# Expert numbers of eight blocks in one word: TensorE loads a packed word and shifts, in place of one load per block and use

## The chip, the core and the metric

The kernel runs on one core of a Trainium2 chip. The metric is the device time of one launch in microseconds. A core has five engines that each run their own list of instructions in order and wait for each other by semaphores: TensorE (PE, matrix products; its weight loads are shown apart as PEld), VectorE (DVE), ScalarE (ACT), GpSimd (POOL) and SyncE (SP, here used to start transfers). An engine's list also holds instructions that no arithmetic unit sees: loads of a number from on-chip memory into a register, arithmetic on registers, waits. They are done by the engine's sequencer; the profile marks those of TensorE with PEldq and does not count them as busy.

## The reference

Four layers follow each other on 4096 tokens (2 sequences of 2048) of 256 numbers, each as `x = x + layer(layernorm(x))`: a linear attention with cumulative gates, a dense feed-forward layer (256 to 1024 to 256), a gated linear attention with 4 heads, and a layer of experts. Only the last bears on the change:

```python
scores = sigmoid(x @ router_weight.T)                       # 8 experts
masked = ...                                                # the better of 2 groups of 4
topk_idx = top_k(masked, 2)[1]                              # 2 experts for each token
topk_w = take_along_axis(scores, topk_idx); topk_w /= topk_w.sum(-1) + 1e-20
y_e = (silu(x @ w_gate[e]) * (x @ w_up[e])) @ w_down[e]     # 256 -> 128 -> 256
out = sum over the token's two experts of weight * y_e  +  shared expert
```

## The kernel before

All work is cut into 8 units of 512 tokens. The first rounds run the first attention of unit u+1 beside the dense layer of unit u; then come rounds in which the second attention (kind `l1`, letter `a` in the tables of order) of unit u+1 runs beside the routing and the shared expert (kind `moe`, letter `b`) of unit u. Every engine's list is written out by hand as a string of steps per round (`ORDER`, tables `l1s`, `l1e`, `l1o`, `tail`): the text order of a string is the order on that engine.

The routed experts do not run unit by unit. Two units form a pair q (four pairs). For each pair GpSimd scatters every token's row twice into a buffer in main memory, sorted by expert and padded so that each run of 128 rows, a block, belongs to one expert. A pair has at most 23 blocks, worked on in 12 steps of two blocks (the last step has one). These are the steps that the tables call `k` (and `K` for the last pair in `tail`):

- `L` on SP: load the two blocks' rows (`blk_x`). `S` on SP: store the two blocks' results (`rows_out`).
- `X` on PE: transpose the two blocks. ACT then makes the high part `blk_xh`, DVE the low part `blk_xl` (a float32 product is done as three products of a rounded part and a rest, `mm3`, lines 305 to 307).
- `G` on PE: gate and up projection, two blocks of six matmuls with 256 columns. ACT and DVE then make silu(gate) times up (`blk_s`; on ACT the three passes of lines 1112, 1114 and 1116).
- `H` on PE: transpose `blk_s`; ACT makes `blk_hh`, DVE `blk_hl`.
- `Y` on PE: down projection, two blocks of three matmuls. ACT copies it out (`hfull`, line 1428).

In steady state PE's order is `H(i) G(i+1) Y(i) X(i+2)`, ACT's is `G(i+1) Y(i) X(i+2) H(i+1)`. X, G, H and Y share a ring of three PSUM banks (`psB`), with the semaphores `full_B0..2` and `free_B0..2`. In the rounds `l1e` and `l1o` (pairs 0 to 2) these steps stand between those of the second attention; in `tail` the rest of pair 2 and the whole of pair 3 stand almost alone, and after them GpSimd gathers the results of the last pair and adds them to the output.

Which expert a block belongs to is known only at run time. DVE works it out per pair in `table_dve` (lines 1261 to 1272) from the counts of tokens per expert, on one partition, in 24 columns: `eb` is the expert of each block. It leaves two rows of whole numbers in `tab`: row 0 is the expert times `EXPERT` (768 columns), the place of the expert's weights in `mh` and `ml`; row 1 is the block's first row in the sorted buffer. SP loads a number of row 1 for each transfer (line 1354). PE loads a number of row 0 for each block in `G` (line 1377) and again for each block in `Y` (line 1391), 92 times each:

```python
v = pe.value_load(tab[0:1, q % 2, 0, b:b + 1], min_val=0, max_val=(NE - 1) * EXPERT)
```

In the built program one such line is a TENSOR_LOAD, a fused register instruction and an assertion of the bounds; then, for each of the matmul triples that use `v`, a fused register instruction makes the address in `mh` and a register addition the one in `ml`.

Of the kernel before, what the change touches and what calls it, by code (L numbers as in the profile page):

```python
# [33 lines left out]
def layout(parts):  # L34
    at, out = 0, {}
    for name, cols in parts:
# [8 lines left out]
                      ("w1", KT * F1), ("w2", NF * D)])  # L45
GU, EXPERT = 2 * IE, KT * 2 * IE + D
# [9 lines left out]
                      ("block", 24)])  # L56
# [15 lines left out]

SLOTS = 2 * UT
NBLOCK = (2 * SLOTS + NE * (P - 1)) // P
NSTEP = (NBLOCK + 1) // 2


ROWS = (NE - 1) * SLOTS + (NBLOCK - SLOTS // P) * P


def step_blocks(i):
    return [b for b in (2 * i, 2 * i + 1) if b < NBLOCK]


def step_dmas(q, i):

    same = [j for j in range(NSTEP) if j % 2 == i % 2]
    return q * sum(len(step_blocks(j)) for j in same) + sum(len(step_blocks(j)) for j in same if j <= i)
# [11 lines left out]
    "blk": ["X0", "G0", "X1"]  # L100
           + [x for i in range(NSTEP - 2) for x in (f"H{i}", f"G{i + 1}", f"Y{i}", f"X{i + 2}")]
           + [f"H{NSTEP - 2}", f"G{NSTEP - 1}", f"Y{NSTEP - 2}", f"H{NSTEP - 1}", f"Y{NSTEP - 1}"],
}
RING = {"l0": 2, "l1": 2, "ffn": 3, "moe": 2, "blk": 3}
RING_NAME = {"l0": "A", "l1": "C", "ffn": "B", "moe": "F", "blk": "B"}
# [12 lines left out]
def build(nc, x, wm1, wm2, wg, wgk, small, scratch, rows_in, rows_out, out):  # L118
# [5 lines left out]
    with ctx:  # L124
# [74 lines left out]
        tab = sb("tab", [1, 2, 2, 24], i32)  # L199
# [49 lines left out]
        class Use:  # L249
# [3 lines left out]
            def __init__(self, kind, u, name):  # L253
                n, names = RING[kind], USES[kind]
                i = names.index(name)
                before = NU * len(USES["ffn"]) // n if kind == "blk" else 0
                self.n = before + u * (len(names) // n) + i // n
# [806 lines left out]
        def moe_pe(pe, U, s):  # L1064
# [24 lines left out]
            elif s == "ps":  # L1089
# [3 lines left out]
                pe.matmul(use.ps[:, 0:(NT + 1) * NE], col("one", 1).to_broadcast([P, P]), flat(pre[:, u % 2, :, :]),  # L1093
# [51 lines left out]
        ROUTE = (26, 27)  # L1145
        PLACE = (6, 7)

        def route_dve(dve, u):
# [4 lines left out]
            n = [u // 2 * sum(ROUTE) + u % 2 * ROUTE[0]]  # L1153
# [36 lines left out]
            q, r = u // 2, u % 2  # L1190
# [24 lines left out]
            assert n[0] == u // 2 * sum(ROUTE) + (sum(ROUTE) if r else ROUTE[0]), n[0]  # L1215
# [3 lines left out]
        def slots_dve(dve, u):  # L1219

            q, r = u // 2, u % 2
            use = Use("moe", u, "ps")
            use.filled(dve)
            if r:
                dve.tensor_copy(counts, use.ps[0:1, NT * NE:(NT + 1) * NE]).then_inc(S("moe_cnt"), 1)
# [12 lines left out]
        TAB = 9  # L1238

        def table_dve(dve, q):  # L1240
# [16 lines left out]
            if q >= 2:  # L1257
                Use("blk", q - 2, f"Y{NSTEP - 1}").filled(dve)
                for i in range(2):
                    dve.wait_ge(S(f"yst{i}"), 16 * step_dmas(q - 2, NSTEP - 2 + i))  # L1260
# [10 lines left out]
            dve.tensor_scalar(tab[:, q % 2, 0, :], eb, float(EXPERT), None, ALU.mult).then_inc(S("moe_tab"), 1)  # L1271
            dve.scalar_tensor_tensor(out=tab[:, q % 2, 1, :], in0=eb, scalar=float(SLOTS), in1=at_, op0=ALU.mult,
                                     op1=ALU.add).then_inc(S("moe_tab"), 1)
            assert n[0] == (q + 1) * TAB

        def moe_dve(dve, U, s):
# [20 lines left out]
            elif s == "tab" and u % 2:  # L1297
                table_dve(dve, u // 2)
# [7 lines left out]
        def moe_pool(pool, U, s):  # L1306
# [4 lines left out]
            elif s[:-1] == "scat":  # L1311
                j = int(s[-1])
                pool.wait_ge(S("moe_slot"), u + 1)
                if j == 0:
                    pool.wait_ge(S("clear"), 16 * 2 * (NU - 2))
                    if u >= 4:
                        for i in (NSTEP - 2, NSTEP - 1):
                            Use("blk", u // 2 - 2, f"X{i}").filled(pool)
                for k in range(2):
                    index = slot[:, u // 2 % 3, u % 2, k, j:j + 1]  # L1320
# [18 lines left out]
        def blk_sp(sp, U, s):  # L1339
# [9 lines left out]
            else:  # L1349
                if i == 0 and q >= 2:  # L1350
                    sp.wait_ge(S("comb"), 2 * NT * (q - 1))
# [542 lines left out]
```

## Time and profile before

| | |
|---|---|
| median of three runs | 1223.58 us (1221.12 to 1225.96) |
| the profiled execution | 1225.25 us, of which the span from the first to the last instruction is 1223.5 us |
| PE busy | 991.8 us, 81% of the span, 7028 matmuls |
| DVE, ACT, POOL busy | 764.6, 504.3, 431.3 us |
| mean granted clock of TensorE | 0.888 |

The share of busy time is an average. The page's 40 slices of 30.6 us show three stretches: up to slice 23 both attentions with the dense layer and the first routing; from there the rounds with the routed experts; in the last slices PE falls to 7 tenths and then, in the last one, to nothing, while POOL ends the work. "Idle before" is the time in which an engine did nothing just ahead of an instruction, with the instruction that ended it; where it ends by "issue", no other engine was late. A matmul's end is modelled, and matmuls overlap: the start-to-start distance of two rows tells more than their length.

### The profile page before, as it was taken

How to read it: one execution, taken by the hardware profiler on the slowest of the kernel's cores; microseconds unless marked ns; L12 is line 12 of the kernel's file. 1: busy time of each engine (PE TensorE's matmuls, PEld its weight loads, DVE VectorE, ACT ScalarE, POOL GpSimd, SP SyncE). 2: the span in 40 equal slices, each digit the busy share in tenths (PEclk: the TensorE clock that was granted, in tenths of full speed). 3: DMA queues.
4: the chain of work that ended last, by engine and by line, in shares of the span. 5: the costliest groups of instructions: out<-in, count | busy, mean ns of one | idle time of the engine just before them, and what ended most of it. 6: DMA issues, size and time to landing. Idle time of an engine off the chain costs nothing. (4 is left out here: it accounts for less than half of the span.)

```text
span 1223.5 us, 20702 instructions
## 1 busy us (share of the span) xinstructions
PE 991.8 (81%) x7028; PEld 775.5 (63%) x7028; DVE 764.6 (62%) x1637; ACT 504.3 (41%) x903; POOL 431.3 (35%) x395
## 2 busy tenths in 40 slices
PE   5689999999999999796777789898889898777740
PEld 4366767676757576674666667776677686656530
DVE  4885757575757664645566687676877778742332
ACT  4363535353535353472414154354435453433420
POOL 1224242424151515061242414044652455432226
PEclk9899999999999999797778799798788989976775
DMA  3160706070606000310010122114342143433435
GB/s 139 62 224 2 241 2 232 3 241 2 241 2 232 2 36 2 103 45 21 17 52 18 52 70 95 61 49 138 86 131 57 57 121 87 125 126 111 101 82 99
DMA packets 83396, 109.01 MB, mean 89 GB/s; under 512 B 6880, under 2 KB 71264, under 8 KB 83296
## 3 DMA queue, kind: packets, MB, share of 16 engines
q1 hardware_dynamic: 72544, 86.71, 21.3%
q0 software_dynamic: 10752, 20.98, 7.2%
q8 instruction: 61, 1.00, 0.3%
q14 instruction: 39, 0.32, 0.1%
HBM read 37.41 MB, written 70.25 MB: 88 GB/s over the span
## 5 line engine op out<-in xcount | busy, mean ns | idle before, releaser
L763 POOL TENSOR_TENSOR hl<-hfull,hh 128x512 fp32r<-128x512 f32 x64 | 82.0, 1283 | 89.7 <-ACT hh L735 89.6
L667 DVE TENSOR_TENSOR am<-psA,sm 128x1024 f32<-128x1024 f32 x64 | 76.6, 1217 | 57.5 <-PE psA L532 51.6
L305 PE MATMUL psB<-mh,blk_xh 128*128 x184 | 67.6, 367 | 37.3 <-DVE blk_xl L1438 23.9
L758 POOL TENSOR_TENSOR x<-x,sm 128x1024 f32<-128x1024 f32 x8 | 22.4, 2805 | 212.3 <-DVE xn_b L358 212.3
L688 POOL TENSOR_TENSOR qx<-qp,sm 128x512 f32<-128x512 f32 x64 | 66.2, 1041 | 58.0 <-DVE qp L649 34.0
L305 PEld LDWEIGHTS psB<-mh,blk_xh 128*128 128x128 f32 x184 | 42.8, 232 | 51.4 <-issue 50.7
L305 PE MATMUL psB<-mh,hh 128*128 128x256 f32 x256 | 72.8, 284 | 0.0
L1321 POOL DMA_INDIRECT rows_in<-xn_moe,slot x64 | 63.5, 992 | 22.3 <-issue 17.3
L307 PE MATMUL psB<-mh,hl 128*128 128x256 f32 x256 | 71.2, 278 | 0.0
L306 PE MATMUL psB<-ml,hh 128*128 128x256 f32 x256 | 71.2, 278 | 0.0
L305 PE MATMUL psB<-xh_b,mh 128*128 128x512 f32 x128 | 53.9, 421 | 16.9 <-DVE xl_b L417 16.9
L730 ACT ACTIVATE hfull<-psB,sm 128x512 f32<-128x512 f32 x64 | 43.8, 685 | 57.2 <-PE psB L307 35.6
L1112 ACT ACTIVATE blk_s<-psB 128x256 f32<-128x256 f32 (+1 forms) x48 | 18.0, 374 | 119.4 <-PE psB L307 119.4
L1030 POOL TENSOR_TENSOR vgap<-vgap,sm 128x1024 f32<-128x1024 f32 x8 | 17.1, 2142 | 138.3 <-ACT qx L921 138.3
L532 PE MATMUL psA<-qx,kf 64*128 64x512 f32 x256 | 65.5, 629 | 0.0
L1444 DVE TENSOR_TENSOR blk_s<-blk_s,psB 128x256 f32<-128x256 f32 (+1 forms) x48 | 19.5, 407 | 69.9 <-ACT blk_s L1116 69.9
L307 PE MATMUL psB<-mh,blk_xl 128*128 x184 | 60.8, 331 | 0.0
L306 PE MATMUL psB<-ml,blk_xh 128*128 x184 | 60.8, 331 | 0.0
L305 PEld LDWEIGHTS psB<-mh,hh 128*128 128x128 f32 x256 | 48.0, 187 | 6.7 <-issue 6.7
L1058 POOL TENSOR_TENSOR t<-t,vgap 128x512 f32<-128x512 f32 x16 | 21.2, 1327 | 87.7 <-DVE t L1008 87.7
L307 PE MATMUL psB<-xh_b,ml 128*128 128x512 f32 x128 | 51.5, 402 | 0.0
L306 PE MATMUL psB<-xl_b,mh 128*128 128x512 f32 x128 | 51.2, 400 | 0.0
(322 smaller groups left out, 3227.8 us busy)
## 6 DMA issues: line engine op xcount, KB each, us to landing
rows_in<-zero_rows SPq DMA_DIRECT2D x4, 3072.0 KB, 12.3
rows_out<-zero_rows SPq DMA_DIRECT2D x4, 3072.0 KB, 20.7
blk_x<-rows_in SPq DMA_DIRECT2D x92, 128.0 KB, 2.1
rows_out<-hfull SPq DMA_DIRECT2D x92, 128.0 KB, 1.7
rows_in<-zero_rows SPq DMA_DIRECT2D x2, 2944.0 KB, 11.5
rows_out<-zero_rows SPq DMA_DIRECT2D x2, 2944.0 KB, 19.3
x<-in_x SPq DMA_DIRECT2D x8, 512.0 KB, 4.1
between<-x SPq DMA_DIRECT2D x8, 512.0 KB, 2.7
```

Of the source, the lines that this page charges most:

```text
L305: pe.matmul(psum, wh, xh, start=first, stop=False, skip_group_check=True)
L306: pe.matmul(psum, wh, xl, start=False, stop=False, skip_group_check=True)
L307: return pe.matmul(psum, wl, xh, start=False, stop=last, skip_group_check=True)
L532: last = pe.matmul(use.ps[:, g, :], kf[rows, hf, c * P:(c + 1) * P], qx[rows, c % 2, :], start=True, stop=True)
L667: dve.tensor_tensor(am[:, 2 * (c % 2):2 * (c % 2) + 2, :].rearrange("p g (h t) -> p (g h) t", h=4), use.ps.rearrange("p g (h t) -> p (g h) ...
L688: pool.tensor_tensor(heads(qx[:, c % 2, :]), bc(qp0[:, hf, c * P:(c + 1) * P], 1, [P, 4, P]), bc(col("hm16", 4), 2, [P, 4, P]), ALU.mult). ...
L730: act.activation(hfull[:, j % 2, :], use.ps, ACT.Gelu, bias=col("b1", NF)[:, j:j + 1])\
L758: pool.tensor_tensor(x1[:, p, :, :], x1[:, p, :, :], bc(col("b2", D), 1, [P, NT, D]), ALU.add)\
L763: pool.tensor_tensor(hl[:, j, :], hfull[:, j % 2, :], hh[:, j, :], ALU.subtract)\
L1058: pool.tensor_tensor(o, o, gate1[:, 2 * i:2 * i + 2, :], ALU.mult).then_inc(S("l1_on"), 1)
L1321: pool.indirect_dma_start(rows_in[u // 2 % 2], bass.IndirectOffsetOnAxis(ap=index, axis=0), moe_xn[j], None).then_inc(S("scat"), 16)
L1444: dve.tensor_tensor(to, to, gu[:, :, 0:IE], ALU.mult).then_inc(S("blk_g"), 1)
```

## The change

`tab` keeps the row of places for SP in its first 24 columns. In place of the 24 weight offsets, three columns follow: each holds the expert numbers of eight blocks, three bits for each, made as a sum of `eb` times a new constant `octal` (1, 8, 64, ... 8 to the 7th, three times over). PE loads one such word when it first comes to one of its eight blocks, keeps it in a register, and takes a block's expert from it by a shift, a mask and a multiplication. The three words of four pairs make 12 loads. The same edit turns the fixed numbers of steps into lists per pair (`GROUPS`, `NSTEP`, `block_uses`, `ROUNDS`), with the same values, so that on ACT, POOL and SP the order of instructions and waits is the one of before (the constants tile `sm` alone grows, from 1122 to 1146 columns).

```diff
@@ table_dve @@
-            dve.tensor_scalar(tab[:, q % 2, 0, :], eb, float(EXPERT), None, ALU.mult).then_inc(S("moe_tab"), 1)
-            dve.scalar_tensor_tensor(out=tab[:, q % 2, 1, :], in0=eb, scalar=float(SLOTS), in1=at_, op0=ALU.mult,
+            dve.scalar_tensor_tensor(out=tab[:, q % 2, 0:24], in0=eb, scalar=float(SLOTS), in1=at_, op0=ALU.mult,
                                      op1=ALU.add).then_inc(S("moe_tab"), 1)
+            dve.wait_ge(S("moe_tab"), 2 * q + 1)
+            link(dve.tensor_tensor(st, eb, col("octal", 24, 1), ALU.mult))
+            link(dve.tensor_reduce(at_[:, 0:3], st.rearrange("p (a b) -> p a b", b=8), axis=AX.X, op=ALU.add))
+            dve.tensor_copy(tab[:, q % 2, 24:27], at_[:, 0:3]).then_inc(S("moe_tab"), 1)
@@ blk_sp @@
-                v = sp.value_load(tab[0:1, q % 2, 1, b:b + 1], min_val=0, max_val=ROWS - P)
+                v = sp.value_load(tab[0:1, q % 2, b:b + 1], min_val=0, max_val=ROWS - P)
...
+        experts = {}
+
+        def expert(pe, q, b):
+
+            if (q, b // 8) not in experts:
+                experts[q, b // 8] = pe.value_load(tab[0:1, q % 2, 24 + b // 8:25 + b // 8], min_val=0,
+                                                   max_val=8 ** 8 - 1)
+            return (experts[q, b // 8] >> (3 * (b % 8)) & (NE - 1)) * EXPERT
@@ blk_pe, G and Y @@
-                    v = pe.value_load(tab[0:1, q % 2, 0, b:b + 1], min_val=0, max_val=(NE - 1) * EXPERT)
+                    v = expert(pe, q, b)
@@ the constants @@
+        "octal": np.broadcast_to((8 ** (np.arange(24) % 8)).astype(f32), (P, 24))})
```

On PE, step `G1` of pair 0, first block, before; `free_B1` and `free_B2` say that `blk_xl` is made and the bank is free, and the wait stands on the load:

```order
L1377 TENSOR_LOAD tab [waits free_B2,free_B1]
L1377 ISA x2
L305 ISA
L305 MATMUL psB<-mh,blk_xh 128x256
L306 REGISTER_ALU
L306 MATMUL psB<-ml,blk_xh 128x256
L307 MATMUL psB<-mh,blk_xl 128x256
```

The same place now (its lines are lower by nine in the changed file, since the helper moved):

```order
L314 REGISTER_ALU [waits free_B2,free_B1]
L314 REGISTER_ALU
L314 ISA
L314 MATMUL psB<-mh,blk_xh 128x256
L315 REGISTER_ALU
L315 MATMUL psB<-ml,blk_xh 128x256
L316 MATMUL psB<-mh,blk_xl 128x256
```

The load, the fused instruction and the assertion are gone; a shift and a mask stand in their place, and the wait stands on the shift. Next, on PE, the first block of step `Y0` of pair 0, before; the waits are for `blk_hl` and the bank:

```order
L1391 TENSOR_LOAD tab [waits free_B0,free_B2]
L1391 ISA x2
L305 ISA
L305 MATMUL psB<-mh,blk_hh 128x256
L306 REGISTER_ALU
L306 MATMUL psB<-ml,blk_hh 128x256
L307 MATMUL psB<-mh,blk_hl 128x256
```

And now:

```order
L314 ISA [waits free_B0,free_B2]
L314 MATMUL psB<-mh,blk_hh 128x256
L315 REGISTER_ALU
L315 MATMUL psB<-ml,blk_hh 128x256
L316 MATMUL psB<-mh,blk_hl 128x256
```

In `Y` nothing is left but the address: the expert's offset is still in a register from `G`. Third, on DVE, the end of the table, before:

```order
L1269 TENSOR_TENSOR t<-sm,t 1x24 [waits moe_tb]
L1270 TENSOR_SCALAR t<-t 1x24 [waits moe_tb]
L1271 TENSOR_SCALAR tab<-t 1x24 [waits moe_tb]
L1272 SCALAR_TENSOR_TENSOR tab<-t 1x24
L1015 TENSOR_TENSOR ol<-psA,oh 128x512 [waits l1_oh] x2
```

And now:

```order
L1278 TENSOR_SCALAR t<-t 1x24 [waits moe_tb]
L1279 SCALAR_TENSOR_TENSOR tab<-t 1x24 [waits moe_tb]
L1282 TENSOR_TENSOR t<-t,sm 1x24 [waits moe_tab]
L1283 TENSOR_REDUCE t<-t 1x3 [waits moe_tb]
L1284 CAST tab<-t 1x3 [waits moe_tb]
L1024 TENSOR_TENSOR ol<-psA,oh 128x512 [waits l1_oh] x2
```

One small operation is gone and three that wait for each other are new, before DVE goes on to the attention's `ol`. Over the whole program PE has 12 TENSOR_LOADs where it had 184, 300 fused and assertion instructions where it had 644, and 448 register operations where it had 276; its 5618 matmul instructions (a transpose of a float32 tile is one) and their waits are in the same order.

## Rows read from the trace of the kernel before

**Rows 1.** Stretches: busy us of PE, PEld, DVE, ACT, POOL; granted clock; DMA share; GB/s.
```profile
700.00:1056.00 356.00, 308.46 (x1740) 258.79 (x1738) 266.57 (x690) 164.99 (x358) 151.62 (x135) 0.89 0.31 93
1056.00:1184.00 128.00, 90.49 (x448) 74.59 (x448) 50.53 (x142) 47.63 (x110) 32.14 (x32) 0.76 0.38 102
1184.00:1223.50 39.50, 0.23 (x2) 0.00 (x0) 6.97 (x16) 0.39 (x1) 24.73 (x26) 0.50 0.47 93
```
**Rows 2.** Sequencer instructions by line: ns min/median/max, first and last start.
```profile
L1377 PEldq TENSOR_LOAD <-tab x92: 295/302/618, 713.1 to 1177.0; - x92
L1377 PEldq FUSED_REGOPS  x92: 151/151/165, 713.6 to 1177.4; - x92
L1377 PEldq SEQ_ASSERT  x92: 18/18/24, 713.9 to 1177.6; - x92
L305 PEldq FUSED_REGOPS  x276: 46/46/46, 713.9 to 1183.1; - x138
L306 PEldq ALU_OP  x276: 32/32/42, 714.1 to 1183.2; - x138
```
**Rows 3.** One load of line 1377 alone, and line 305 just behind it.
```profile
L1377 PEldq TENSOR_LOAD <-tab x1: 299/299/299, 1105.7 to 1105.7; - x1
L305 PE MATMUL psB<-mh,blk_xh x1: 577/577/577, 1106.4 to 1106.4; 128*128 x1
```
**Rows 4.** Chain of waits, one step of pair 3: start us, us, what.
```profile
1163.27 0.88 issue
1164.15 0.38 PE psB L305
...
1165.12 0.40 issue
...
1166.50 0.30 issue
...
1167.42 0.27 issue
...
1170.17 1.20 issue
```
**Rows 5.** Timeline, PE, same step: two triples of `G` and the load between them.
```profile
1164.72 0.28 PE L306 MATMUL psB<-ml,blk_xh 128*128 x1
1164.84 0.28 PE L307 MATMUL psB<-mh,blk_xl 128*128 x1
1165.52 0.39 PE L305 MATMUL psB<-mh,blk_xh 128*128 x1 [0.40 <-issue]
```
**Rows 6.** Timeline, ACT: the copy of `Y` in that step, and in an earlier one.
```profile
1126.04 0.60 ACT L1428 ACTIVATE hfull<-psB 128x512 f32<-128x512 f32 x1 [0.32 <-PE psB L307]
1168.35 0.60 ACT L1428 ACTIVATE hfull<-psB 128x512 f32<-128x512 f32 x1 [0.53 <-PE psB L307]
```
**Rows 7.** Timeline, PE at the lower clock: end of `G`, start of `Y`.
```profile
722.42 0.41 PE L307 MATMUL psB<-mh,blk_xl 128*128 x1
722.64 0.41 PE L305 MATMUL psB<-mh,blk_hh 128*128 x1
```
**Rows 8.** What PE waited for from 700 to 1056: us, times, longest.
```profile
PE psB L305 <- issue: 12.4, 34, 0.7
PE psB L305 <- DVE blk_xl L1438: 7.2, 5, 2.2
```
**Rows 9.** Chain of waits from 985 to 1056, shares by line.
```profile
by line: issue 12.0%; PE psB L305 8.6%; PE psB L306 5.1%; PE psB L307 5.0%; PE accA L851 4.7%; PE psA L305 4.2%; PE psA L307 4.0%; PE psA L306 4.0%; DVE gm L1175 3.8%; DVE t L1182 3.5%; DMA blk_x<-rows_in 2.9%; PE psB L1371 2.7%; DVE st L14
```
**Rows 10.** Timeline, DVE: two operations of the table.
```profile
1080.33 0.17 DVE L1270 TENSOR_SCALAR t<-t 1x24 f32<-1x24 f32 x1
1080.53 0.17 DVE L1271 TENSOR_SCALAR tab<-t 1x24 int32<-1x24 f32 x1
```
**Rows 11.** What SP waited for, whole span: us, times, longest.
```profile
SPq L1345 <- DMA rows_in<-xn_moe,slot: 3.2, 1, 3.2
```
**Rows 12.** The constants' transfer: KB, us from issue to landing.
```profile
sm<-in_small SPq DMA_DIRECT2D x1, 561.0 KB, 4.8
```

More of the change, by code:

```diff
@@ L45 @@
                       ("w1", KT * F1), ("w2", NF * D)])
+TOPK = 2
 GU, EXPERT = 2 * IE, KT * 2 * IE + D
@@ L253, in __init__ @@
             def __init__(self, kind, u, name):
+                if kind == "blk":
+                    i = NU * len(USES["ffn"]) + 4 * sum(NSTEP[:u]) + block_uses(NSTEP[u]).index(name)
+                    self.n, self.ps = i // 3, psB[:, i % 3, :]
+                    self.full, self.free = f"full_B{i % 3}", f"free_B{i % 3}"
+                    return
                 n, names = RING[kind], USES[kind]
                 i = names.index(name)
-                before = NU * len(USES["ffn"]) // n if kind == "blk" else 0
-                self.n = before + u * (len(names) // n) + i // n
+                self.n = u * (len(names) // n) + i // n
                 ahead = [x for x in names if x[0] == "x" and names.index(x) % n == i % n]
@@ L1092, in moe_pe @@
                 pe.wait_ge(S("moe_pre"), u + 1)
-                pe.matmul(use.ps[:, 0:(NT + 1) * NE], col("one", 1).to_broadcast([P, P]), flat(pre[:, u % 2, :, :]),
+                pe.matmul(use.ps[:, 0:(NT + 1) * NE], col("one", 1).to_broadcast([P, P]), flat(pre[:, PLACE[u], :, :]),
                           start=True, stop=False, skip_group_check=True)
@@ L1152, in route_dve @@
             scf = flat(sc[:, :, :])
-            n = [u // 2 * sum(ROUTE) + u % 2 * ROUTE[0]]
+            n = [sum(ROUTE + PLACE[v] for v in range(u))]
             def mark(ins):
@@ L1257, in table_dve @@
             if q >= 2:
-                Use("blk", q - 2, f"Y{NSTEP - 1}").filled(dve)
-                for i in range(2):
-                    dve.wait_ge(S(f"yst{i}"), 16 * step_dmas(q - 2, NSTEP - 2 + i))
+                Use("blk", q - 2, f"Y{NSTEP[q - 2] - 1}").filled(dve)
+                for i in (NSTEP[q - 2] - 2, NSTEP[q - 2] - 1):
+                    stored_rows(dve, q - 2, i)
             link(dve.tensor_tensor(over, bc(counts, 2, [1, NE, NE]), bc(col("rows", NE, 1), 1, [1, NE, NE]), ALU.is_gt))
@@ L1363, in blk_pe @@
             use = Use("blk", q, s)
-            blocks = step_blocks(i)
+            blocks = step_blocks(q, i)
             use.claim(pe)
@@ L1604, in rounds @@
                 edge(b, "stored", unit(NU - 2))
-            def pair(q):
-                return (q,) if 0 <= q < NU // 2 else None
             def sparse_rounds(name):
                 edge("l1", "rounds", None)
-                for r in range(NU - 1):
-                    more = {"k": ("blk", pair(r // 2 - 1)), "z": ("comb", pair(r // 2 - 2) if r % 2 == 0 else None)}
-                    run(beside(name, "l1", unit(r + 1), "moe", unit(r), unit(r + 2) if r + 2 < NU else None,
-                               "l1s" if r < 2 else "l1o" if r % 2 else "l1e", more))
-                q = NU // 2 - 1
-                more = {"k": ("blk", pair(q - 1)), "z": ("comb", pair(q - 1)), "K": ("blk", pair(q)),
-                        "Z": ("comb", pair(q))}
-                run(beside(name, "l1", None, "moe", unit(NU - 1), None, "tail", more))
+                for r, (table, work) in enumerate(ROUNDS):
+                    more = {c: (kind, None if q is None else (q,)) for c, (kind, q) in work.items()}
+                    run(beside(name, "l1", unit(r + 1) if r + 1 < NU else None, "moe", unit(r),
+                               unit(r + 2) if r + 2 < NU else None, table, more))
             edge("l0", "start", None)
```

129 lines of the change are left out of this document (67 added, 62 removed).

## The prediction, made before the changed kernel was run

> **What bounds the kernel now.** I read the stretches first [rows 1]. The first load of the table on PE starts at 713.1 us [rows 2], so nothing before 700 us holds an instruction of PE that the change touches. In the last 39.5 us PE does 0.23 us of work, POOL gathers and adds, and nothing of it depends on PE's register work. So the change acts on two stretches: the rounds from 700 to 1056 us, where PE is busy 308 of 356 us (87%) and DVE 267 (75%), and the tail from 1056 to 1184 us, where PE is busy 90 of 128 us and no other engine comes near that.
>
> What the busy share hides is in the sequencer's rows [rows 2]. A use of the table costs a TENSOR_LOAD (median 302 ns, up to 618), a fused instruction of 151 ns and an assertion of 18 ns, and then 46 ns for the address. One place shows what that takes end to end [rows 3]: the load starts at 1105.7 us and the first matmul that uses its number at 1106.4 us. The chain of waits gives the same as time between the end of DVE's `blk_xl` and PE's start: 0.88 us of "issue" from 1163.27, and the matmul starts at 1164.15 [rows 4]. This 0.88 comes once in each step of the tail. Inside a step the chain stays on PE and shows three more pieces of issue, 0.40, 0.30 and 0.27 us, before the second block of `G` and the two blocks of `Y` [rows 4].
>
> **The cost of one use, old and new.** From load to matmul there are 0.75 us, of which 299 + 151 + 18 + 46 = 514 ns are the four instructions [rows 2, 3]; so about 58 ns lie behind each of the four. Removed by the change are the first three: 299 + 151 + 18 + 3 x 58 = 0.64 us. A register operation lasts 32 ns [rows 2], with the same 58 ns behind it 0.09; a shift and a mask are 0.18 us. The fused address in `G` has one step more than before (four for three, a multiplication): I take 46 to 61 ns. So a first use in `G` falls by 0.64 - 0.18 = 0.46 us. The two new operations depend on each other, which the trace does not show: they cost between 0.06 us (32 ns each with nothing behind) and 0.42 us (as long as the dearest register instruction, 151 ns plus 58, each); I stay at 0.18, from the row of the same kind of instruction, ALU_OP. In `Y` nothing replaces the three instructions, and 0.64 us of sequencer time go per block.
>
> A first block of eight still loads: 12 places keep the old price and pay about 0.09 more for the mask.
>
> **The tail: 17 steps.** What counts is PE's stall, not the sequencer's time. A regular pair of matmuls is 0.12 us apart at the higher clock; over the second load of `G` it is 1165.52 - 1164.84 = 0.68 [rows 5], a stall of 0.56, of which the trace calls 0.40 idle because the modelled end of the matmul ahead covers 0.16. By the same addition the two pieces of `Y` (0.30 and 0.27) are stalls of 0.46 and 0.43. In this step the load's whole price comes off the chain at the start (0.46) and at the second block (0.56, since after the change only 0.18 + the address stand there and six matmuls ahead cover them). For `Y` it does not all come off: ACT makes three passes of silu, then copies `Y`, then makes `blk_xh`, in that order, and its copy waited only 0.53 us for PE [rows 6]. Once `Y` is 0.53 us earlier ACT's own list is what is late next. So this step gains 0.46 + 0.56 + 0.53 = 1.55 us.
>
> At the lower of the clock's two levels (1.2 GHz; granted 0.76 in this stretch [rows 1] is the lower level for 48% of the time) matmuls are 0.21 us apart and the sequencer keeps ahead: before a load for `Y` at 722 us the matmuls stand 722.64 - 722.42 = 0.22 apart, without a stall [rows 7]. There a step gains the 0.46 at its start and at most ACT's wait, 0.32 in the step at 1126 us [rows 6], of which I take half: 0.6 us. Half the steps of each kind give (1.55 + 0.6) / 2 = 1.08, times 17 is 18.3 us. Four steps of the tail begin with a word's load (block 16 of pair 2; blocks 0, 8 and 16 of pair 3): less 4 x 0.46 = 1.8. I take 16 us.
>
> On the queue's side a rule of the Trainium skill speaks against this part of the gain. Advanced Engine Details and Errata, section Sequencer Loop, says that other engine instructions can be read and queued while a control instruction executes, and Engine Queue Depths gives TensorE 64 places; by that alone all loads but those behind a wait would be covered by matmuls queued ahead. The trace agrees only at the lower clock [rows 7] and contradicts it at the higher one [rows 5], since three matmuls of `Y` last 0.35 us there and the sequencer needs more for the next block. By the rule alone the tail would gain 13 x 0.46 = 6 us.
>
> **The rounds: 5 of them.** PE waited 12.4 us by issue for `psB` triples, in 34 places [rows 8]; with 0.16 more in each that is a stall of 17.8 us, and five first uses behind `blk_xl` add 5 x 0.46 = 2.3. Eight words are loaded there, at about 0.4 each 3.2 less: 17 us of stall go. How much reaches the end depends on whether PE is the chain. In the one round that the chain view reaches, from 985 to 1056 us, the PE lines it names make 38% and issue 12% [rows 9], beside DVE's routing; I carry six tenths: 10 us. Bounds are 0 (DVE's list decides every round) and 17.
>
> **What the rest costs.** DVE's table loses one operation that did not wait for its neighbour and gains three that wait for each other; such operations stand 0.20 us apart [rows 10], so about 0.5 us more for each pair. SP starts a pair's loads behind the table, but it also waits for the scattered rows, and of the two those came last where SP waited [rows 11], so the table is covered; the cover gone, 0.5 us a pair would be 2. Behind the table on DVE stands the attention's `ol`, for which PE's transposes wait: of 0.5 us in three rounds I take 0.2 in all. The constants grow by 24 of 1122 columns: 2% of 4.8 us [rows 12], 0.1 us at the start.
>
> Sum: 16 + 10 - 0.3 = 25.7, say 26 us. The profiled execution took 1225.25 us; 1199 by its own time. It stands 1.7 us above the median of the runs, 1223.58, so I predict 1198 us.
>
> **The rivals.**
> - Rounds bound by DVE: only the tail gains, fully (16 us, 1208) or at its first uses alone (6 us, 1217). For it: DVE is 75% busy in the rounds and its routing lines stand in the chain [rows 1, 9]. Against: PE is busier, and half of that round's chain is PE or its issue.
> - Everything carries and the clock rises: 17 us from the rounds and 16 from the tail; and with the tail's granted clock at the rounds' 0.89 the lower level's share falls from 48% to 22%, which shortens twelve `G` matmuls by 0.26 x 12 x 0.09 = 0.3 us a step, 5 us in 17. Together 38 us, 1186 and less. For it: the granted clock is higher where PE is busier (0.89 at 87%, 0.76 at 71% [rows 1]). TensorE: Matmul & The Clock Gate, Part 1, says that the throttled state is the default and that activity releases it; these rows agree.
> - Hidden anyway: the shift and mask at 0.42 us and longer address instructions eat the first uses, ACT's list eats `Y`, DVE the rounds. 1218 to 1224. Against: 0.64 us are certain to go from `Y`.
> - Slower: the clock falls in the rounds. PE arrives earlier, waits longer for DVE, and drops to the lower level more often. Its 308 busy us at 0.89 are 252 at full speed; at the tail's 0.76 they would be 373, 65 more, of which six tenths carry: 39 us, 1237. It decides from a granted clock of about 0.80, where the loss equals the 26 us. Against it: the change takes away PE's idle time, and no row shows the clock falling where PE is denser.
>
> **How the numbers follow.** Forecast (1187 to 1206): 0.56. Rounds bound by DVE (1206 to 1217): 0.21. All carried and the clock up (below 1187): 0.13. Hidden: 0.06. Slower: 0.04. Half a percent, 6 us, is about what a measurement tells from no change: faster 0.90, same 0.06, slower 0.04. The range leaves out the deepest part of the third case, the hidden and the slower one, and the last microseconds of the second: 1181 to 1213; it takes in the shift and mask at either bound (17 x 0.24 = 4 us less, 17 x 0.12 = 2 us more).
>
> **What would show it.** In the changed profile the tail's issue behind `blk_xl` should be about 0.42 us, and still 0.9 to 1.0 at the four words; `G` at the higher clock should run its twelve matmuls without a gap; ACT's copy of `Y` should follow its silu passes with almost no idle time; a step of pair 3 should take 6.0 to 6.4 us where it took 7.2 (1170.17 + 1.20 - 1164.15 [rows 4]). The stretch from the first use to 1056 should be shorter by some 10 us, and the 39.5 us at the end unchanged. The forecast is wrong if the issue behind `blk_xl` stays above 0.6 us, if the rounds keep their length, or if the granted clock moves by more than 0.05 in either stretch.

## The result, and the profile of the changed kernel

The changed kernel took 1180.7 us (median; 1176.6 to 1181.9) where the kernel before took 1222.4 on the same chip: a ratio of 0.964 [0.961, 0.968], 42 us, where 26 were forecast. The sign and the places were right and two sizes were not. The profiled execution took 1181.9 us, its span 1180.1.

Three landmarks on ACT cut both spans at the same places of the program: the first silu pass on `blk_s`, the last one on `qp` (the shared expert of the last unit), the last copy of `Y`. Between the first two lie the rounds, between the last two the tail. The windows up to these landmarks, before and then after, answer to [rows 1] (the columns are the same; the first silu is at 716.2 and 715.2 us):

```profile
700.00:1065.30 365.30, 316.40 (x1793) 265.65 (x1792) 272.16 (x708) 167.90 (x366) 152.46 (x135) 0.89 0.32 93
1065.30:1184.30 119.00, 82.78 (x396) 67.73 (x395) 44.94 (x124) 44.76 (x103) 31.30 (x31) 0.74 0.37 103
1184.30:1223.50 39.20, 0.00 (x0) 0.00 (x0) 6.97 (x16) 0.35 (x1) 24.73 (x26) 0.50 0.47 94
```

```profile
700.00:1044.70 344.70, 298.79 (x1790) 255.88 (x1789) 278.68 (x712) 167.17 (x365) 152.79 (x134) 0.90 0.33 98
1044.70:1141.00 96.30, 64.96 (x396) 55.88 (x395) 45.45 (x125) 44.15 (x102) 31.48 (x31) 0.85 0.44 126
1141.00:1180.10 39.10, 0.00 (x0) 0.00 (x0) 6.69 (x16) 0.38 (x1) 24.59 (x26) 0.52 0.48 97
```

The end keeps its 39 us. The rounds went from 349.0 to 329.5 us (19.5 less; 10 forecast), the tail from 119.0 to 96.3 (22.7 less; 16 forecast), and its granted clock from 0.74 to 0.85. Three profiles with the same instructions on PE have 323.7 to 329.5 us in the rounds and 93.4 to 98.2 in the tail (table below), so these are sizes, not decimals.

The sequencer's rows of PE answer to [rows 2]: twelve loads are left, and the two new kinds of work cost what was assumed. The first group is of the whole span, the second of one first use in `G`, from 1103 to 1104 us (two ALU_OPs, shift and mask, and the address of four steps at 60 ns):

```profile
L1377 PEldq TENSOR_LOAD <-tab x12: 298/308/493, 712.4 to 1119.7; - x12
...
L314 PEldq ALU_OP  x2: 36/36/36, 1103.3 to 1103.4; - x2
L314 PEldq FUSED_REGOPS  x2: 46/53/60, 1103.5 to 1103.8; - x2
```

The chain of waits in pair 3 answers to [rows 4]: issue behind `blk_xl` is 0.47 instead of 0.88 us, 0.99 where a word is loaded (1119.53), and inside this step PE has no issue left; PE's work is followed by ACT's silu, its copy of `Y`, its `blk_xh` and DVE's `blk_xl`.

```profile
1107.64 0.70 DVE blk_xl L1459
1108.34 0.47 issue
1108.82 0.38 PE psB L314
1110.53 0.39 ACT blk_s L1121
1110.95 0.43 ACT blk_s L1123
1111.72 0.58 ACT hfull L1449
1112.30 0.50 ACT blk_xh L1432
...
1119.53 0.99 issue
```

The timeline of PE in that step, at the end of the first block of `G` and the start of the second, answers to [rows 5]: 0.12 us from start to start where 0.68 stood.

```profile
1109.27 0.28 PE L314 MATMUL psB<-mh,blk_xh 128*128 x1
1109.39 0.28 PE L315 MATMUL psB<-ml,blk_xh 128*128 x1
1109.51 0.28 PE L316 MATMUL psB<-mh,blk_xl 128*128 x1
1109.62 0.28 PE L314 MATMUL psB<-mh,blk_xh 128*128 x1
```

What PE waited for from 700 to 1040 us, in us, times and longest, answers to [rows 8]: 1.5 us of issue in two places, where 12.4 in 34 stood.

```profile
PE psB L314 <- issue: 1.5, 2, 1.3
PE psB L314 <- DVE blk_xl L1459: 6.7, 6, 2.5
```

### The profile page after: what moved, and what is told of

Read it like the earlier page. It is cut to its first block and busy times, and to the rows that moved or that the text cites. A ratio compares the mean times of both kernels' runs of the same rounds, so it can differ in the third digit from the quotient of the medians.

```text
span 1180.1 us, 20366 instructions
## 1 busy us (share of the span) xinstructions
PE 961.5 (81%) x7028; PEld 759.3 (64%) x7028; DVE 762.6 (65%) x1645; ACT 502.8 (43%) x903; POOL 432.7 (37%) x395
## 5 line engine op out<-in xcount | busy, mean ns | idle before, releaser
L676 DVE TENSOR_TENSOR am<-psA,sm 128x1024 f32<-128x1024 f32 x64 | 76.7, 1218 | 62.1 <-PE psA L541 56.2
L314 PE MATMUL psB<-mh,blk_xh 128*128 x184 | 61.4, 334 | 22.5 <-DVE blk_xl L1459 18.8
L314 PEld LDWEIGHTS psB<-mh,blk_xh 128*128 128x128 f32 x184 | 39.9, 217 | 30.8 <-issue 30.4
L316 PE MATMUL psB<-mh,blk_xl 128*128 x184 | 57.4, 312 | 0.0
L315 PE MATMUL psB<-ml,blk_xh 128*128 x184 | 57.4, 312 | 0.0
L613 ACT ACTIVATE oh<-accA 128x512 fp32r<-128x512 f32 x16 | 9.4, 590 | 102.0 <-PE accA L565 102.0
```

Source lines behind the costliest of these rows:

```text
L314: pe.matmul(psum, wh, xh, start=first, stop=False, skip_group_check=True)
L315: pe.matmul(psum, wh, xl, start=False, stop=False, skip_group_check=True)
L316: return pe.matmul(psum, wl, xh, start=False, stop=last, skip_group_check=True)
L676: dve.tensor_tensor(am[:, 2 * (c % 2):2 * (c % 2) + 2, :].rearrange("p g (h t) -> p (g h) t", h=4), use.ps.rearrange("p g (h t) -> p (g h) ...
```

## The experiments

Theory 1: PE's list sets the pace, and what its sequencer spends beyond the cover of queued matmuls falls out in full, in the rounds too; in the tail the clock adds to it. Rival: the prediction's own weights (six tenths in the rounds; half of the tail's steps gain little). Medians, ratios to the kernel before on the same chip with 95% intervals, and the two stretches of each profiled execution, in us:

| kernel | median | ratio | rounds | tail |
|---|---|---|---|---|
| before | 1222 to 1225 | 1 | 349.0 | 119.0 |
| changed | 1180.7 | 0.964 [0.961, 0.968] | 329.5 | 96.3 |
| changed, once more | 1177.5 | 0.962 [0.960, 0.965] | 326.2 | 98.2 |
| offsets loaded in the rounds | 1201.4 | 0.982 [0.979, 0.985] | 348.4 | 98.0 |
| offsets loaded in the tail | 1200.7 | 0.982 [0.980, 0.985] | 328.1 | 115.9 |
| word loaded at each use, rounds | 1216.0 | 0.995 [0.993, 0.997] | 363.9 | 96.4 |
| word loaded at each use, tail | 1215.6 | 0.995 [0.993, 0.997] | 330.3 | 129.3 |
| word loaded for `Y` only, tail | 1190.5 | 0.975 [0.973, 0.977] | 325.1 | 111.0 |
| before, loads ahead of the waits | 1195.3 | 0.979 [0.973, 0.985] | 341.5 | 97.5 |
| register moves added | 1176.8 | 0.962 [0.959, 0.966] | 323.7 | 93.4 |
| met waits, 5 and 7 | 1186.2 | 0.968 [0.965, 0.972] | 334.8 | 97.4 |
| met waits, 9 and 13 | 1199.4 | 0.980 [0.977, 0.983] | 331.9 | 112.0 |
| the same, in `G` behind its wait | 1219.3 | 0.999 [0.996, 1.002] | 347.6 | 117.7 |
| more DVE work in the rounds | 1185.3 | 0.968 [0.965, 0.971] | 333.7 | 97.0 |
| before, PE filled in pair 3 | 1219.6 | 0.997 [0.995, 0.999] | 346.3 | 114.4 |
| changed, PE filled in pair 3 | 1175.0 | 0.960 [0.957, 0.962] | 325.5 | 92.0 |
| shift ahead of the waits | 1174.8 | 0.962 [0.960, 0.965] | 323.9 | 92.4 |
| shift ahead and filled | 1172.5 | 0.958 [0.954, 0.961] | 331.7 | 88.0 |
| the same, once more | 1170.7 | 0.957 [0.954, 0.960] | 328.0 | 89.0 |
| the same, three words first | 1173.3 | 0.959 [0.956, 0.962] | 329.2 | 88.7 |

**The word loaded again at each use, in one stretch.**

```
-            if (q, b // 8) not in experts:
+            if again or (q, b // 8) not in experts:   # again: not in the tail / in the tail / Y in the tail
```

> The changed kernel, with the word loaded again at each of the 114 uses in the rounds (pairs 0 and 1, and pair 2 up to G5 and Y4); the tail is left as changed. Theory 1 (PE's list sets the pace of the rounds, so every stall of it reaches the end): the rounds get back what they had gained, 21 us, and the shift besides in G: 1202 to 1205 us. Rival (six tenths of a stall carry, as the prediction had it, and the rest of the 42 us came from the tail and its clock): 1191 to 1194 us.

> The changed kernel, with the word loaded again at each of the 66 uses in the tail (pair 2 from G6 and Y5, pair 3); the rounds are left as changed. Theory 1: 16 us of stall and 5 us by the clock come back, 1200 to 1203 us, with a granted clock of about 0.76 in the tail. Rival (the tail is worth 16 us alone, its clock changes nothing): 1195 to 1198 us.

> The changed kernel, with the word loaded again at the uses of Y in the tail alone (34 uses). Theory 1 with ACT's list as the limit of a tail step: PE ends Y and X about 0.55 us before ACT is through with silu, two loads cost Y about 0.9 us at the higher clock and nothing at the lower one, so a step loses 0 to 0.35 us: 1183 to 1187 us. Rival (PE's list sets the step of the tail also in Y): 17 steps lose about 0.9 us each, 1193 to 1196 us.

The first two lost 35 us each, far more than either theory gave (21 to 24 and 19 to 22 by theory 1). A use here pays the load of before and the new shift and mask behind it, in `Y` too; in the rounds PE's idle time by issue came out as follows.

```profile
PE psB L314 <- issue: 37.5, 62, 2.6
```

Each slowed only its own stretch, so the two parts are separate. `Y` alone cost 9.7 us against the first median of the changed kernel and 12.9 against the second, between the two expectations. The view of the tile `hfull` on ACT in the tail, of this kernel and then of the changed one, says how: ACT's copies waited for PE 12.3 us in 12 places, where 1.9 in 3 stood.

```profile
L1452 ACT ACTIVATE hfull<-psB x14: 384/597/598, 1065.9 to 1149.0; 128x512 f32<-128x512 f32 x12, 128x256 f32<-128x256 f32 x2
...
  PE psB L316: 12.3, 12
```

```profile
L1449 ACT ACTIVATE hfull<-psB x14: 384/579/599, 1068.1 to 1141.0; 128x512 f32<-128x512 f32 x12, 128x256 f32<-128x256 f32 x2
...
  PE psB L316: 1.9, 3
```

**One stretch of the change alone.** Beside the words the table keeps the 24 offsets, and one stretch loads them as before.

```
+            dve.tensor_scalar(tab[:, q % 2, 27:51], eb, float(EXPERT), None, ALU.mult)
...
+            if again:
+                return pe.value_load(tab[0:1, q % 2, 27 + b:28 + b], min_val=0, max_val=(NE - 1) * EXPERT)
```

> The changed kernel, but in the five rounds the expert's offset is loaded at each use as before (the table keeps the 24 offsets beside the words; no shift in the rounds); the tail uses the words. Theory 1 (in the rounds every stall of PE's sequencer reaches the end): the rounds' 19.5 us come back, 1195 to 1202. Rival (the prediction's carry of six tenths, 10 us): 1187 to 1193.

> The mirror of it: offsets loaded at each use in the tail alone, words in the rounds. Theory 1 (stalls, and the clock that falls again with PE's idle time): the tail's 22.7 us come back, 1198 to 1205. Rival (the prediction's sum of 16 us without the clock): 1193 to 1197. The two kernels' losses should add up to the change's 42 us, if the parts are separate.

Both came out by theory 1: 20.7 and 20.0 us over the changed kernel's 1180.7, together 40.7 of the change's 42. In the first, PE's issue from 700 us to the end of the rounds is back at before's size [rows 8]:

```profile
PE psB L314 <- issue: 11.7, 35, 0.7
```

**The loads of before, ahead of the waits of `G` and `Y`.**

```
+            if s[0] in "GY":
...
+                vs = [pe.value_load(tab[0:1, q % 2, 0, b:b + 1], ...) for b in blocks]
             use.claim(pe)
...
-                    v = pe.value_load(tab[0:1, q % 2, 0, b:b + 1], ...)
+                    v = vs[n]
```

> The kernel before, its 184 loads kept, but each step's loads are issued ahead of the waits of G and of Y and not behind them. Theory 1 (PE's own list sets the pace; a load counts wherever PE's matmuls queued ahead do not cover it): the 0.64 us that stood behind each wait for blk_xl go into the wait's shadow, 17 steps of the tail and 5 rounds, but the two loads of a step still stand one behind the other and the second of G and those of Y are only half covered: about half of the change's 42 us, 1200 to 1208. Rival A (only the place behind a wait matters): as fast as the packed words, 1181 to 1188. Rival B (the sequencer's total time matters, wherever it is spent): no gain, 1219 to 1225.

1195.3, between the expectations: the tail is nearly as short as the changed kernel's (97.5 us), the rounds have only 7.5 of their 19.5 us (341.5). In the tail PE waits at `G` for `blk_xl`, and loads in that wait's shadow cost little: 0.36 us of issue are left behind it where 0.88 stood. The two loads ahead of `Y` still cost 0.68 us of PE's time:

```profile
1120.89 0.36 issue
...
1122.94 0.68 issue
1123.62 0.39 PE psB L305
```

A step at the full clock takes 5.57 us for it (1121.26 to 1126.83), where the changed kernel's take 5.1 to 5.2. The tail is as short all the same because its clock was granted at 0.90 in this profile and at 0.85 in the changed kernel's; at 0.90 the changed kernel's instructions took 93.4 (register moves added). In the rounds PE seldom waits for `blk_xl` (4 times in this profile), and the time of two loads in series is spent wherever they stand; that is my reading of the 12 us left there.

**The sequencer's time without a read of memory.** The first try wrote `pe.reg_mov(spare, 0)`, 5 times in `G` and 7 times in `Y`; no such instruction was left in the program (448 ALU_OPs on PE, as in the changed kernel), so it is one more run of the changed kernel (1176.8). The next ones use waits on semaphores that have long had their value.

```
+            else:
+                for name, count in (("l0_kw", 1), ("l0_qx", 1), ..., ("moe_tab", 2 * q + 2))[:extra]:
+                    pe.wait_ge(S(name), count)
             return (experts[q, b // 8] >> (3 * (b % 8)) & (NE - 1)) * EXPERT
```

> The changed kernel, and at each use that is not a word's load 5 (in G) or 7 (in Y) register moves that nothing needs, on PE's sequencer, in place of the time that the load took: 172 uses, and no memory is read. Theory 1 (the sequencer's time alone counts, not that it reads memory): if a move takes what ALU_OP takes, 0.09 us with what lies behind it, 0.45 and 0.63 us come back per use and the time goes back to before's, 1214 to 1226. Rival (the reading of memory is what stops PE, for instance because it waits for what is queued): 1181 to 1192.

> The changed kernel, and at each use that is not a word's load five (G) or seven (Y) waits on semaphores that have long had their value, in place of the time that the load took; no memory is read. A wait that is met takes 51 ns on PE's sequencer and 0.106 us to the next instruction: 0.42 to 0.74 us a use, about what the change removed. Theory 1 (the sequencer's time alone counts): the time goes back to that of the kernel before, 1214 to 1228. Rival (the memory read of the load is what stops PE): the time of the packed words, 1175 to 1185.

> As the run with five and seven met waits, with nine (G) and thirteen (Y): in that run two waits shared one instruction, so that it put back only 0.21 and 0.32 us a use, half of what the change removed, and cost 5.5 us. Here 4 and 6 instructions stand at a use, 0.42 and 0.64 us, and still no memory is read. Theory 1 (the sequencer's time alone counts; half of it is covered by matmuls queued ahead, and what is beyond the cover falls out in full): 1208 to 1225. Rival (the read of memory stops PE): the loss goes on as the first half did, 1188 to 1196.

> As the run with the long waits, but in G the met waits stand behind the shift, mask and multiplication, and so behind the wait for blk_xl or for a free psB, where the load of before stood (there they stood ahead of it, in its shadow). Theory 1 (the sequencer's time alone counts, by its place): another 17 steps of the tail and a part of the rounds lose 0.42 us each, 7 to 12 us over that run's 1199.4: 1206 to 1213. Rival (what is missing to the kernel before is the read of memory): no more than 3 us over it, 1196 to 1203.

With five and seven, two waits shared an instruction, so half the time was put back, and 1186.2 lies just above the rival's range: 5.5 us were lost against the first median, 8.7 against the second, an eighth to a fifth of the gain. So most of such a delay doesn't show (some of it by the tail's clock, 0.89 here); how much of it was hidden under queued matmuls and how much in the wait for `blk_xl` was not separated. With nine and thirteen, half of the gain was lost (1199.4), between the expectations. In that kernel the met waits of `G` stand ahead of its wait for `blk_xl`; from 1122 to 1125 us five instructions carry them; four are done by 1123.1, and the fifth is the one held up, for 1335 ns:

```profile
L1383 PEldq EVENT_SEMAPHORE  x5: 51/51/1335, 1122.7 to 1123.1; - x5
```

The last of the four puts the shift, mask and multiplication first, and so the met waits behind `blk_xl`, where the load of before stood. No more is read than in the changed kernel, and the whole gain is gone: 1219.3, more than theory 1 expected. The chain in pair 3, over two steps, has before's issue again (0.95 to 0.99 against the 0.88 of [rows 4]):

```profile
1148.98 0.70 DVE blk_xl L1467
1149.68 0.99 issue
...
1155.92 0.70 DVE blk_xl L1467
1156.62 0.95 issue
```

So what a load cost was its time on the sequencer, by its place; that it reads memory is not needed to explain the loss. For the rounds of the two long variants the profiles say 331.9 and 347.6, a larger step than their stalls explain (below); that part rests on one profile each.

**Has DVE room in the rounds?**

```
+        def more(q, s, dve):        # behind G and H of the blocks in the rounds
...
+                dve.tensor_copy(zero_rows[:, :], zeros[:, 0:1].to_broadcast([P, D]))...
```

> The changed kernel, and behind some 60 operations of the blocks on DVE in the rounds (behind the multiplication for G and the remainder of H) one copy of 128x256 that nothing needs: about 0.4 us each, 24 us of DVE in all, 276 busy us becoming 300 of 336. Theory 1 (PE's list sets the pace of the rounds, DVE has room): 1178 to 1186. Rival (the prediction's four tenths: DVE is the chain for four tenths of a round): four tenths of 24, 1187 to 1193.

The copies were cheaper than expected, 17 us in all (60 at 285 ns, the view of that line):

```profile
L1459 DVE COPY zero_rows<-zeros x60: 271/285/2912, 716.0 to 1029.9; 128x256 f32<-128x256 f32 x60
```

They cost 4.6 us against the changed kernel's first median and 7.8 against the one beside it (1177.5): a quarter to nearly half of the 17. Four tenths would be 6.8. The 1185.3 us lie in theory 1's range, but only because the copies were cheap: DVE does hold up a part of the rounds, and this run does not speak for theory 1's "room".

**The clock.** Five matmuls a step that nobody reads keep PE busier in pair 3, in the kernel before and in the changed one.

```
+            if s[0] == "X" and q == 3:
...
+                for _ in range(5):
+                    pe.matmul(psC[0][:, 0:D], gh[:, 0:P], gh[:, 0:D], start=True, stop=True, ...)
```

> The changed kernel with five matmuls of 128x256 whose result nobody reads, put on PE behind each transposition of X in the last pair of the tail (60 in all, some 0.6 us of PE a step). Theory 1 with its clock part (the tail gained 22.7 us and not 16 because PE became denser there and its clock was granted more often): PE is denser again, the granted clock of the tail rises from 0.83 to 0.90 and more, a step loses part of what it still spends at the lower level: 1173 to 1179. Rival (the clock follows from something else, or the added work stands in the way of H): 1182 to 1190.

> The kernel before, all its loads kept, with the five unread matmuls of 128x256 on PE behind each transposition of X in the last pair. Theory 1: the granted clock of the tail rises as it did in the changed kernel, but at the higher clock the matmuls run into the sequencer's loads, so that little comes of it: 1219 to 1225. Rival (the clock alone is worth its 5 us with the loads too): 1214 to 1218.

Both times lie in theory 1's ranges (1175.0 and 1219.6). Windows over the eleven full steps of pair 3 (first silu to first silu of `G`): before, before filled, changed, changed filled. The granted clock is the third number from the end.

```profile
1102.74:1179.46 76.72, 52.59 (x252) 43.32 (x251) 26.44 (x60) 28.61 (x65) 22.10 (x22) 0.74 0.41 105
```

```profile
1095.21:1168.62 73.41, 47.50 (x305) 38.94 (x303) 26.30 (x60) 28.65 (x66) 22.01 (x22) 0.98 0.41 108
```

```profile
1077.20:1137.43 60.23, 40.33 (x252) 34.98 (x251) 26.92 (x60) 28.24 (x65) 22.19 (x22) 0.87 0.51 134
```

```profile
1067.42:1126.11 58.69, 43.55 (x306) 39.06 (x304) 26.17 (x59) 27.98 (x65) 22.06 (x22) 0.94 0.52 138
```

The fill raised the clock in both (0.74 to 0.98, 0.87 to 0.94). With the clock nearly equal at 0.98 and 0.94 the change takes 73.41 - 58.69 = 14.7 us, with the clocks as they were 16.5. This doesn't leave a fixed share to the clock, since its worth depends on the loads. With the loads, 0.24 more of it brought only 3.3 us of 76.7: the matmuls then ran into the loads. Without the loads it brings more, as the tails of two further profiles with the changed kernel's instructions on PE show (register moves added; changed, once more):

```profile
1036.10:1129.60 93.50, 61.45 (x397) 52.64 (x395) 45.24 (x125) 43.93 (x103) 31.38 (x31) 0.90 0.46 130
1040.40:1138.60 98.20, 67.79 (x396) 58.58 (x395) 45.14 (x125) 44.23 (x102) 31.21 (x31) 0.83 0.44 124
```

With the 96.3 us at 0.85 above, that is 4.7 us for 0.07. And the loads keep the clock down: with the offsets loaded in the tail alone, the tail's clock is 0.76. Packed words at the clock of before, 0.74, were not run.

**Shift ahead of the waits, and a best version.**

```
+            if s[0] in "GY":
...
+                vs = [expert(pe, q, b) for b in blocks]
+                for v in vs:
+                    pe.to_reg(v)
             use.claim(pe)
```

> The changed kernel, with the word's load, shift, mask and multiplication put ahead of the waits of G (for both blocks). Theory 1: what stands behind the wait falls from 0.44 to about 0.25 us in each step of the tail and at some waits in the rounds: 17 x 0.19 = 3.2 and about 1 more, 1176 to 1178 us; the four words of the tail go under the wait as well, 4 x 0.5 = 2, so 1174 to 1178 in all. Rival (the register work is covered already, or the sequencer does not get that far ahead): 1180 to 1182 us.

> The shift, mask and multiplication ahead of the waits of G, as in the run before with these alone, and the same five unread matmuls a step in the last pair. Theory 1 with its clock part: 1166 to 1172, as the two gains are in different places. Rival (the added work costs what it gives): 1174 to 1182.

> The changed kernel once more, for the comparison on one chip with the next. A build with the same instructions on PE (the one whose register moves left none) had a median of 1176.8, the changed kernel 1180.7: 1175 to 1182 expected by either theory.

> The shift, mask and multiplication ahead of the waits of G, and the five unread matmuls a step in the last pair, once more. Theory 1 (the first use's 0.42 us go into the wait's shadow, and a clock at its higher level in pair 3 is worth 2 to 4 us): 4 to 9 us under the run before this one, 1168 to 1175. Rival (the differences seen between these builds are scatter): within 3 us of it.

> The fastest kernel so far (shift ahead of the waits, unread matmuls in pair 3; 1170.7 and 1172.5) with the three words of a pair loaded together ahead of its first X, behind the table. Theory 1: at blocks 8 and 16 a step takes 5.33 us and the others 4.92, so two steps of the tail and some of the rounds gain 0.4 us, and the three loads stand in PE's wait for the rows: 1 to 3 us less, 1167 to 1171. Rival (the three loads, 1.9 us in series, stand in the way of the rounds' layer-1 work): 1172 to 1177.

By its ratio the shift alone can't be told from the changed kernel (0.962 both), nor for certain the fill alone. Both together can: 1170.7 beside 1177.5 for the changed kernel in the same comparison, 6.9 us less, in theory 1's range; the first run of both, 1172.5, lay between the expectations. Its chain shows 0.24 us of issue behind `blk_xl` where the changed kernel had 0.47, and 0.12 from matmul to matmul:

```profile
1093.92 0.70 DVE blk_xl L1468
1094.63 0.24 issue
1094.86 0.38 PE psB L314
1095.24 0.12 PE psB L315
```

and the window of its pair 3 has 54.08 us at a granted clock of 1.00:

```profile
1071.44:1125.52 54.08, 40.55 (x305) 35.52 (x304) 26.13 (x58) 27.76 (x65) 21.76 (x22) 1.00 0.55 148
```

Loading the three words first made all full steps of pair 3 4.8 to 5.0 us long, as expected, but the median is 1173.3, in the rival's range: no gain that can be told from scatter.

## Why the prediction came out short

**The prices were right.** Shift and mask at 36 ns with some 60 behind each, 0.46 us off a first use (0.88 to 0.47, so 0.41, measured), `G` at the higher clock without a gap, ACT's copy behind its silu almost without idle time, the words at 0.99: all as stated. The end kept its length. What DVE's table and the constants cost was not measured by itself. One sum of the rivals is wrong: 308 busy us at a granted clock of 0.89 are 274 at full speed and 361 at 0.76, not 252 and 373, which makes "slower" 32 us and not 39, deciding from 0.78 and not 0.80; nothing in the forecast hangs on it.

**First failing step: "I carry six tenths" (10 us for the rounds; measured 19.5, and 20.7 by undoing them alone).** The 17 us that were counted came out, and more. The carry was taken from how much of one round's chain PE's lines and issue make up [rows 9], as if what is not PE's were time in which a stall is free. Loading the offsets again in the rounds alone cost 20.7 us at the end, twice the 10. Where that time stood: in the profiles, the times from the start of the matmul ahead to the start of each first matmul of a triple of `G` or `Y` (waits for other engines included), summed from 700 us to the end of the rounds, beside the rounds' length, in us:

```
words again 33.0  326.2     load ahead      51.5  341.5
changed     36.6  329.5     rounds offsets  56.3  348.4
wait delay  38.2  334.8     waits behind    56.4  347.6
long waits  47.7  331.9     before          57.6  349.0
                            rounds load     74.6  363.9
```

From the changed kernel to before 21.0 us of such time make 19.5 us of length, and from before to the word loaded at each use 17.0 make 14.9: nine tenths, on both sides. The long waits contradict a fixed share: 11.1 us more of such time than in the changed kernel make 2.4 us of length, 9.0 of the 11.1 at `Y`; with the met waits of `G` behind `blk_xl`, 8.7 us more, all at `G`, make 15.7. So what a stall costs here seems to depend on its place, and "nearly in full" holds for the change as a whole. The run with more DVE work shows that this doesn't mean DVE is free: DVE's additions carry a quarter to a half as well. PE waits for DVE's `blk_xl` and DVE for PE's results in turn, and the shares of a chain don't divide a delay between them. That is how I read the two together; which places of a round pass DVE's delay on was not tried.

**Second failing step: "Half the steps of each kind", as if the change left the clock where it was (16 us for the tail; measured 22.7, and 20.0 by undoing it alone).** The prices of both kinds of step hold roughly. Steps of pair 3 from the first matmul of one `G` to that of the next, before and then changed, each at the lower and at the full clock:

```profile
1135.79:1142.62 6.83, 4.93 (x24) 4.34 (x25) 2.61 (x7) 2.69 (x6) 2.35 (x3) 0.75 0.42 96
1164.15:1171.37 7.22, 4.04 (x25) 3.00 (x25) 2.93 (x8) 2.58 (x6) 3.15 (x4) 1.00 0.43 98
```

```profile
1097.41:1103.66 6.25, 4.82 (x24) 4.37 (x25) 1.96 (x5) 2.74 (x6) 0.00 (x0) 0.73 0.21 64
1103.66:1108.82 5.16, 3.18 (x25) 2.74 (x25) 2.73 (x7) 2.58 (x6) 0.99 (x1) 1.00 0.61 142
```

At the lower clock this step gains 0.6 us (6.83 to 6.25); the six in a row from 1121.47 to 1164.15, at 0.70 to 0.79, take 7.1 on average, which makes 0.9. 0.6 was taken. At the full clock it is 2.1 us (7.22 to 5.16), 0.3 of them from one long load (618 ns, the issue of 1.20 in [rows 4]); 1.55 was taken. The reading of [rows 7] holds in the tail too: at the lower clock the sequencer keeps ahead. Here are the second block of `G` and the first of `Y` in the step of 6.83 us, 0.21 us behind the matmul ahead, loads and all:

```profile
1136.80 0.41 PE L307 MATMUL psB<-mh,blk_xl 128*128 x1
1137.01 0.51 PE L305 MATMUL psB<-mh,blk_xh 128*128 x1
...
1138.17 0.41 PE L307 MATMUL psB<-mh,blk_xl 128*128 x1
1138.38 0.41 PE L305 MATMUL psB<-mh,blk_hh 128*128 x1
```

Of the tail's 14 second blocks of `G` in the kernel before, nine stand at the lower clock, eight of them 0.21 us behind the matmul ahead and one 0.29; the five at the full clock stand 0.43 to 0.76 behind it. So before, a step was about as long at either clock: what the full clock saves in matmuls, the loads take back. Without the loads it is not, 6.25 against 5.16 us. And the mixture did not stay: in the changed kernel three of the 14 stand at the lower clock. A step that went from the lower clock to the full one gained 1.7 to 1.9 us (6.83 or 7.1 to 5.16), and the sum had no term for it. The sign of it was in the prediction: a step of pair 3 was to take 6.0 to 6.4 us, and the changed kernel's take that at the lower clock alone. The half was also misread: 48% of the time at the lower level is not half of the steps, since a step whose `G` and `Y` run at the lower level is granted 0.75 over its whole length.

How the 22.7 us divide is an estimate. Along the 93.4 us at 0.90 and 98.2 at 0.83 of the changed kernel's instructions, its tail would take some 104 us at before's 0.74, beyond the measured points: about 15 us would then be the loads' at the old clock, close to the 16 of the sum, and 8 the clock's. In the other order, clock first, the clock's part is smaller (3.3 us of pair 3's).

**`Y` was sized by ACT's list**, at 0.53 us a step at the full clock. The cleanest comparison is a step at that clock with `Y`'s loads in the way, 5.57 us (loads ahead of the waits), beside one without, 4.92 (shift ahead of the waits, 1088.70 to 1093.62): 0.65, of which 0.12 is issue behind `blk_xl` (0.36 and 0.24). So the term was right.

**The clock** was named among the conditions that would make the forecast wrong, and it did move (0.74 to 0.85). The rival that carried it, "everything carries and the clock rises" (1186 and less), came nearest in time and was right in kind in both of its parts; the 5 us that it gave to the clock lie between the two figures above.

The 6 us that the prediction worked out for a tail in which only the loads behind a wait count are contradicted: undoing the tail alone cost 20.0 us. The Trainium skill's Advanced Engine Details and Errata, Sequencer Loop, says that other engine instructions can be read and queued while a control instruction executes. The traces bear this out at the lower clock, where matmuls 0.21 us apart cover a load between them; at the full clock they don't, and the second block of `G` came 0.43 to 0.76 us behind the matmul ahead.

## What to carry to other kernels

Register work on an engine's sequencer is priced by its place: behind the wait that starts a step it counts in full, in that wait's shadow hardly, and between matmuls by what exceeds them, which here was nothing at the lower clock and 0.3 to 0.6 us a load at the full one. Before a stall is multiplied by a share of the chain, check whether it stands on a loop of waits between engines; here nearly all of it came out. And price a step at both clocks, then ask whether the change moves steps from one to the other: two right prices with the old mixture gave 16 of the tail's 22.7 us. For the same reason compare stretches of two kernels only with their granted clocks beside them.

## What the runs showed of the hardware

- A wait that was already met took 51 ns on PE's sequencer and 0.106 us to the next instruction; up to two waits were put into one such instruction (with five and seven added at a use, 976 such instructions on PE where 540 stood).
- Eleven steps of the kernel before took 76.7 us at a granted clock of 0.74 and 73.4 at 0.98: a third more clock, 4% less time, while the sequencer set the pace. Without the loads, a step took 6.25 us at 0.73 and 5.16 at 1.00.
- Five matmuls a step that nobody reads lifted the granted clock of a stretch from 0.74 to 0.98 and made the steps shorter, not longer (73.4 for 76.7 us).
- Two builds with the same instructions on PE, and the same kernel on another occasion, had medians of 1180.7, 1176.8 and 1177.5 us: differences of up to 4 us between kernels timed on different occasions say little here, those beside each other more.
